# Attention with P times V in two short excursions a period instead of one, and another order of the score matmuls

### Which function is being tuned?

```python
def _attention(x, Wq, Wk, Wv, Wo):
    B, L, D = x.shape
    H = N_HEADS
    dh = D // H
    scale = np.sqrt(dh).astype(np.float32)
    q = (x @ Wq.T).reshape(B, L, H, dh)
    k = (x @ Wk.T).reshape(B, L, H, dh)
    v = (x @ Wv.T).reshape(B, L, H, dh)
    attn = jnp.einsum('blhd,bmhd->bhlm', q, k) / scale
    p = jax.nn.softmax(attn, axis=-1)
    o = jnp.einsum('bhlm,bmhd->blhd', p, v).reshape(B, L, D)
    return o @ Wo.T

x = x + _attention(_tc_rmsnorm(x, t, g1w, g1b, b1w, b1b), Wq, Wk, Wv, Wo)
return x + _swiglu(_tc_rmsnorm(x, t, g2w, g2b, b2w, b2b), gate_w, hid_w, out_w)
# the kernel computes x + this block(x)
```

### What was edited?

In each period TensorE's instructions stand in another order. Before: four times `scores`, `scores_T`, `scores_T`, then `times_v` of both key tiles. After, with "max" for `scores`, "exp" for `scores_T` and "value" for `times_v`: the fourteen calls in the order of the list `ORDER`, one `times_v` after the third "max" and one at the end. The calls, their number and the waits inside them are the same, and so are the programs of the other engines.

```diff
@@ attend
     EXPS = MT * HG
+    ORDER = ("exp", "max", "exp", "exp", "max", "exp", "exp", "max", "value",
+             "max", "exp", "exp", "exp", "value")
     TILES = 4
@@ attend, the program of TensorE, chunk(c), for p in range(PERIODS)
-                        for step in range(PER):
-                            x = p * PER + step
-                            if x < REST and rest >= 1:
-                                scores(c + 1, EARLY + x, item + at, (item + at) % 2)
-                                at += 1
-                            elif x >= REST and rest >= 2:
-                                scores(c + 2, x - REST, item + at, (item + at) % 2)
-                                at += 1
-                            for n_s in range(2 * x, 2 * x + 2):
+                        x, n_s, i = p * PER, p * 2 * HG, 2 * p - 2
+                        for step in ORDER:
+                            if step == "max":
+                                if x < REST and rest >= 1:
+                                    scores(c + 1, EARLY + x, item + at, (item + at) % 2)
+                                    at += 1
+                                elif x >= REST and rest >= 2:
+                                    scores(c + 2, x - REST, item + at, (item + at) % 2)
+                                    at += 1
+                                x += 1
+                            elif step == "exp":
                                 scores_T(c, n_s)
-                        if p == 0 and c > 0:
-                            for i in range(MT - 2, MT):
-                                times_v(c - 1, i)
-                        elif p > 0:
-                            for i in range(2 * p - 2, 2 * p):
-                                times_v(c, i)
+                                n_s += 1
+                            else:
+                                if p == 0 and c > 0:
+                                    times_v(c - 1, MT + i)
+                                elif p > 0:
+                                    times_v(c, i)
+                                i += 1
                         if p == DEN_PERIOD and c > 0:
                             denominators(c - 1, item + at, (item + at) % 2)
                             at += 1
```

### What did one profiled run look like?

One profiled execution on the slowest core, in us unless ns is written; L12 is line 12 of the kernel. 1 busy time (PEld: TensorE's weight loads), 2 busy tenths in 40 slices (PEclk: granted clock), 3 DMA queues, 4 the chain that ended last, 5 costly groups with the idle time before them and its releaser, 6 DMA issues. The chain is left out here.

```text
span 3338.5 us, 38535 instructions
## 1 busy us (share of the span) xinstructions
PE 3162.5 (95%) x14960; PEld 2023.9 (61%) x14960; DVE 1993.6 (60%) x1796; ACT 1419.1 (43%) x2501; POOL 1619.6 (49%) x540
## 2 busy tenths in 40 slices
PE   5999699999999999999999998589999998999999
PEld 4777355445554454545545542468888876888887
DVE  4553678778788787877878871563333337333333
ACT  2221066666666666666666665231111124111111
POOL 2000188788887887878888887222111202212110
PEclk9999599999999999999999998899999998999999
DMA  4444576867869678686786756310000030101001
GB/s 157 175 172 156 105 150 142 190 144 153 181 143 189 145 154 180 141 189 142 149 183 146 147 121 138 136 38 29 29 19 19 31 132 22 42 19 38 19 0 50
DMA packets 120561, 376.87 MB, mean 113 GB/s; under 512 B 10944, under 2 KB 28112, under 8 KB 93664
## 3 DMA queue, kind: packets, MB, share of 16 engines
q0 software_dynamic: 30064, 210.86, 30.5%
q1 hardware_dynamic: 90352, 164.02, 16.8%
HBM read 114.53 MB, written 58.72 MB: 52 GB/s over the span
## 5 line engine op out<-in xcount | busy, mean ns | idle before, releaser
L542 DVE TENSOR_REDUCE p_part<-p_smax 128x1 f32<-128x1024 f32 x1024 | 1186.8, 1217 | 275.7 <-PE p_smax L631 270.8
L528 ACT ACTIVATE p_prob<-p_sT 128x512 f32<-128x512 f32 x2048 | 1078.5, 601 | 608.9 <-PE p_sT L619 548.9
L485 POOL TENSOR_TENSOR p_pair_sum<-p_prob 128x2048 f32<-128x2048 f32 x192 | 886.2, 4616 | 155.8 <-ACT p_prob L528 101.6
L631 PE MATMUL p_smax<-p_kbuf,p_qbuf 96*128 96x512 f32 x2048 | 738.7, 444 | 37.6 <-DMA p_ones<-in_ones 31.6
L1068 PE MATMUL p_bank<-p_h,p_w_part 128*128 128x512 f32 x3072 | 720.1, 390 | 0.0
L619 PE MATMUL p_sT<-p_qbuf,p_kbuf 97*128 97x512 f32 x2048 | 675.8, 406 | 18.5 <-ACT p_prob L528 16.9
L1068 PEld LDWEIGHTS p_bank<-p_h,p_w_part 128*128 128x128 f32 x3072 | 576.5, 188 | 125.9
L631 PEld LDWEIGHTS p_smax<-p_kbuf,p_qbuf 96*128 96x128 f32 x2048 | 334.9, 194 | 401.7 <-DVE p_part L542 281.9
L619 PEld LDWEIGHTS p_sT<-p_qbuf,p_kbuf 97*128 97x128 f32 x2048 | 386.8, 189 | 189.6 <-ACT p_prob L528 108.1
L651 PE MATMUL p_o_ps<-p_prob,p_vbuf 128*32 128x512 f32 x4096 | 500.1, 607 | 0.0
L986 DVE TENSOR_TENSOR p_act_sb<-p_bank,p_act_sb 128x512 f32<-128x512 f32 x128 | 88.5, 691 | 560.0 <-ACT p_act_sb L897 560.0
(11 more groups left out here) (77 smaller groups left out, 1469.0 us busy)
## 6 DMA issues: line engine op xcount, KB each, us to landing
p_total<-p_pair_sum POOLq DMA_DIRECT2D x192, 1024.0 KB, 7.2
qk_scr<-p_out_qk SPq DMA_DIRECT2D x128, 256.0 KB, 2.2
p_kbuf<-qk_scr SPq DMA_DIRECT2D x96, 256.0 KB, 10.9
p_qbuf<-qk_scr SPq DMA_DIRECT2D x96, 256.0 KB, 7.4
p_scratch<-in_w_blocks SPq DMA_DIRECT2D x16, 1536.0 KB, 6.3
p_xc<-in_xT POOLq DMA_DIRECT2D x8, 1024.0 KB, 9.0
v_scr<-p_out_v SPq DMA_DIRECT2D x32, 256.0 KB, 2.2
p_vbuf<-v_scr SPq DMA_DIRECT2D x8, 1024.0 KB, 26.7
```

What stands on the lines that cost most here:

```text
L485: pool.tensor_tensor(out, prob[:, at, :, :], prob[:, at + 1, :, :], ALU.add).then_inc(pair_added, 1)
L528: act.activation(prob[:, i % TILES, h, :], sT[:, s_bank(n), :], ACT.Exp, scale=SCALE).then_inc(exp_done, 1)
L542: dve.tensor_reduce(part[:, k // 2, k % 2:k % 2 + 1], smax[:, slot, :, :], AX_XY, ALU.max).then_inc(smax_free, 1)
L631: mm = pe.matmul(smax[:, slot, half, :], qbuf[0:ROWS, c % 4, h, q * P:(q + 1) * P], kbuf[0:ROWS, c // CPB % 2, h, kc * CH:(kc + 1) * CH], ...
```

### How long did it take before?

| what | value |
|---|---|
| time, median of 3 runs | 3340.49 us (3338.63 to 3340.98) |
| the profiled execution's own time | 3340.26 us |
| its span in the profile | 3338.5 us |
| mean granted TensorE clock | 0.973 |
| TensorE matmul busy | 3162.5 us (95%) |
| VectorE busy | 1993.6 us (60%) |
| ScalarE busy | 1419.1 us (43%) |
| GpSimd busy | 1619.6 us (49%) |
| first and last start of the copy out of `o_ps` (L517, one a stage) | 465.1 and 2074.7 us |

### What happened to the run time?

New time over old: 1.016, so slower.

| what | before | after |
|---|---|---|
| time, median of 6 runs each | 3339.11 us (3338.11 to 3340.98) | 3393.57 us (3388.2 to 3396.47) |
| ratio, 95% interval | | 1.016 [1.0147, 1.0173] |
| span of the profiled execution | 3338.5 us | 3386.5 us |
| mean granted TensorE clock | 0.973 | 0.972 |

The kernel became slower by 1.6%, 54 us. In the profiled executions the attention, from the start of its first score matmul to the end of its last matmul, took 1727.1 us before and 1776.4 us after; the rest of the span was 1611 and 1610 us. So the whole loss lies in the attention; it is 49 us here, since the profiled execution after was the fastest of its six (3388.2 us).

What follows compares the result with a forecast made beforehand. TensorE's attention period of 6.17 us was taken as bound: 0.6 us of waits, mostly removed, less 0.23 us left about 0.35. GpSimd cut 2.8 us a stage to 1.7, 54 us in 32 stages: 3286 us, between 3256 and 3325.

Steps and rivals of the forecast that it cites:

- Most of the 0.6 us of exposed waits should go.: Attention period: VectorE reduces through a mid-period excursion, so most of TensorE's 0.6 us of exposed waits should go.
- One entry and one exit, 0.23 us.: Second P times V excursion adds about 0.10 us entry and 0.13 us for the rest, 0.23 us a period.
- 0.35 us saved: TensorE's net saving per attention period, 2.8 us in each of 32 stages, about 90 us in all.
- GpSimd would keep 1.1 of 2.8 us a stage: GpSimd's 6.18 us cycle of pair sum and accumulating transfer limits the gain; 1.7 us a stage was taken.
- The way to the other side: Single-tile excursion costs 0.7 us while GpSimd holds the period: 0.1 us more in 256 periods, 3366 us; slower 0.11.

### Why was the prediction wrong?

The forecast was 3286 us, the measured time 3393.57 us against 3339.11 us before: wrong in sign.

**The main cause.** A second excursion to the column-tiled matmuls of P times V costs TensorE 0.335 us in each period, and it returned only 0.195 us of waiting for VectorE. The matmul start times show both: beyond the 0.86 us that the matmuls of one key tile take, one excursion is 0.094 us on the way in (0.327 against 0.233 us), 0.138 us in the block and its way out (two of one key tile take 2 x 0.996 us, one of two takes 1.854 us), and 0.103 us on the first matmul behind it, whose weights had not been loaded ahead (0.337 against 0.233 us). The net 0.14 us, in 8 periods and 32 stages, is 36 us of the 54 (an estimate; no run changed it alone). With VectorE's and GpSimd's work halved in both kernels, so that only some 0.1 us of small waits a period was left that the split could take away, the one with the new order and split was still 57.5 us slower (3297.2 against 3239.7 us), and with P times V at full array width in the same type its two sides came 0.33 us closer and the kernel took 3301 us, in a single run. So the cost belongs to going over to the four narrow column tiles and back, and not to the waits of other engines or to the type of the operands. The Trainium skill, TensorEngine Tiling (Array Packing), Key Properties, says that changing the tiling mode, unlike changing the tile, drains TensorE; the 0.33 us that vanished with the tiling agree with that, though no run here shows the drain itself.

**"Most of the 0.6 us of exposed waits should go."** This step failed first. The forecast took the whole 0.6 us a period by which the matmul pairs were slower than their best pace for waits for VectorE, and held that an excursion in mid-period would hide most of it. The 0.6 us were eight matmul pairs of before at 4.32 us less eight at 0.46. But 0.094 of it was the way into the excursion and 0.103 the unloaded weights behind it, parts of the excursion itself, which a second one doubles. The waits for VectorE were 0.374 us, in the third and the fourth pair of maximum matmuls. Of these only the fourth lost its wait. The third still came before VectorE had finished the first reduction: its start distances are 0.31 and 0.34 us in both kernels, where 0.233 us is undisturbed. When the excursion was placed after the second pair instead, with the scores in the order of before, no pair waited for VectorE any more; the usual period was then 6.16 us, as long as before with its 6.17 us, and the kernel took 3360.1 us.

**"One entry and one exit, 0.23 us."** The entry and the way out were sized rightly (0.094 and 0.138 us), and the third part, 0.103 us for weights that were not loaded ahead across the change, was overlooked though the trace of before showed it: the first pair behind the excursion took 0.57 us and the second 0.46. With 0.335 us spent and 0.195 us returned the sum turns from 0.35 us saved to 0.14 us lost a period.

**GpSimd would keep 1.1 of 2.8 us a stage.** The forecast had GpSimd's sums and transfers hold back a part of the gain. This cap never came into play in the usual period: nothing was gained that it could have held back, and GpSimd waited more for ScalarE than before (44.5 us against 31.2 in 600 us). It does hold back irregularly: the period before the last of a stage lasts 7.05 us in the mean and 6.37 in the median, after, and 6.63 and 6.16 before. The excess lies in the six stages that load the next K and V (9.52 and 8.36 us in the mean): two accumulating transfers take 12 to 14 us to land there instead of 7, GpSimd, ScalarE and then TensorE wait, and TensorE's granted clock is 0.50 for 3.4 us or more behind the wait. With the lighter load no stage differed from another.

**What the prediction did not look at.** The last score matmul of a stage reuses the bank of the one two before it. The new order puts three score matmuls in a row at the end of a period, and so that matmul waited: a distance of 0.85 us instead of 0.45. That is 0.4 us a stage, 13 us in all. With a pair of maximum matmuls put back between them in the last period alone the kernel took 3379.9 us, 14 us less, with its interval against before (1.0105 to 1.0139) below that of the kernel after (1.0147 to 1.0173). The 36 us and these 14 us make about 50 of the 54 us; the rest wasn't separated.

**The way to the other side** that the forecast allowed for, an excursion of 0.7 us with GpSimd's cycle holding the period, for 3366 us, named one half of the mechanism, a dearer excursion. It was dearer by 0.1 us, and what decided with it was the gain that stayed away; GpSimd did not hold the usual period.

**The order alone.** With both key tiles together at the end of the new order the kernel took 3456.7 us, since the third and the fourth pair of maximum matmuls stood side by side and started 1.04 us apart. With the split in the old order of scores every usual period was as long as before (6.16 us), but the kernel took 3360.1 us, because the last two periods of a stage were longer by about 0.5 us each in the mean. The last one was longer in every stage, 0.2 us of it at the last score matmul (a distance of 0.64 against 0.45 us). The one ahead of it was longer only in the six stages that load the next K and V (10.47 against 8.36 us in the mean), where the late accumulating transfers start the chain of waits told above; TensorE ran at half its clock for 31 us behind these waits, against 14 us before. These six stages make 15 of the 21 us. Why the same transfers cost more with this order isn't shown.

### What carries over to other kernels?

A wait that shows beside a switch of array tiling may be part of the switch: take the start distances of single matmuls, subtract the undisturbed one, and put each remainder to a wait or to the switch before counting what a split can win. Splitting a tiled block pays only if it takes away more waiting than one more way in, way out and unhidden weight load (here 0.335 us), so lay out both producers and the slot that each one needs before choosing the place; here the place behind the second pair took all usual waits for VectorE away, and was still no gain (3360 against 3339 us), and the one behind the third only half. A view's releaser is no proof: the 0.84 us behind an excursion were put down to VectorE in the kernel after and to no engine with the excursion behind the second pair. When the order changes, look at the exceptions at the end of a loop as well, such as a bank used twice within three matmuls.

### What did the runs show of the hardware?

- The change between matmuls of 128x128 and of 128x32 tiling had a fixed price, 0.335 us an excursion, for one key tile as for two: blocks of 0.996 and 1.854 us leave 0.86 us a tile and 0.138 us once, and in the period in which sixteen more tiled matmuls, those of the denominators, follow directly, 1.72 us are added, twice 0.86. Of the price 0.103 us was a weight load that stayed unhidden behind the excursion. At full width, still in f32, 0.33 us vanished. By the Trainium skill, TensorE: Matmul & The Clock Gate, Step-by-step: what each phase is for, weight loads are pulled ahead of running matmuls when the row groups don't conflict or the load goes to the background buffer. Here the first load behind a tiled block began 1.00 us after the block's first matmul (1120.87 to 1121.87 us), when its 0.996 us were over; at full width it began after 0.56 us (1012.60 to 1013.16 us), within the block's 0.86 us.
- A pair of matmuls that waited for a slot cost 0.18 us, of which only 0.08 us stood ahead of it; 0.10 us went to its weights, which were not loaded ahead (distances of 0.31 and 0.34 us instead of 0.233).
- Halving what a reduction reads, from 1024 to 512 elements a partition, took it from 1217 to 691 ns, and brought the kernel before from 3339 to 3240 us together with GpSimd's lighter sums.
- While 4 MB of K and V were being loaded, accumulating transfers of 1 MB took 12 to 14 us to land instead of 7.2. Behind the idle time of TensorE that followed (1.85 us in one stage of the kernel after) its granted clock was 0.50 for 3.4 us, and the matmuls of P times V of one key tile were busy for 1.89 us instead of 1.06.
